# A relational graph layer: 29 and 18 listed chunks instead of 36 and 23, the other twelve gathered by GpSimd

### What is the reference?

```python
h = jnp.maximum(_layernorm(x, axis=-1), 0.0)                  # x: 12500 x 256
hx = jnp.einsum('ni,rio->rno', h, weight)                     # 8 relations, 256 x 256
msg = hx[edge_type, src]                                      # 212500 edges, sorted by dst
agg = jax.ops.segment_sum(msg, dst, num_segments=12500)
out = x + agg * 0.5 ** 0.5 + h_bias + (h @ loop_weight) * 0.5 ** 0.5
```

### Which lines change?

SyncE gets the chunks of three steps in ten instead of three in eight. ScalarE gets a chunk in every fifth step instead of every fourth, in five pieces instead of four. The twelve chunks that are no longer listed fall to GpSimd, which gathers all that is neither listed nor raw (1518 chunks); the order in which the chunks are consumed and all buffers stay as they were.

```diff
     SYNC_K = K // 2
-    SYNC_STEPS = [range(3, STEPS - 1, 8), range(6, STEPS - 1, 8), range(8, STEPS - 1, 8)]
+    SYNC_STEPS = [range(3, STEPS - 1, 10), range(6, STEPS - 1, 10), range(9, STEPS - 1, 10)]
     SCALAR_K = 4
-    SCALAR_STEPS = range(7, STEPS - 1, 4)
-    SCALAR_ROWS = [(0, 32), (32, 64), (64, 96), (96, 128)]
+    SCALAR_STEPS = range(7, STEPS - 1, 5)
+    SCALAR_ROWS = [(0, 32), (32, 56), (56, 80), (80, 104), (104, 128)]
     SYNC_LOAD = 32
```

### Where does the old version spend its time?

How to read it: one execution, slowest core, us unless ns; L and a number is a source line. 1 busy time by engine, 2 the same in 40 slices (tenths; PEclk the granted TensorE clock), 3 DMA queues, 4 the chain that set the end, 5 groups by cost and what they waited for, 6 DMA issues and landing times.

```text
span 3040.8 us, 45674 instructions
## 1 busy us (share of the span) xinstructions
PE 1703.8 (56%) x10568; PEld 1289.0 (42%) x10568; DVE 1301.0 (43%) x4148; ACT 344.9 (11%) x427; POOL 1519.4 (50%) x1610
## 2 busy tenths in 40 slices
PE   0005646746656656655655665665664664665557
PEld 0003534534444544444444444443443543443446
DVE  3354534534434543443433543543443543443443
ACT  2350100100100100100100110110100100110000
POOL 7426545545544544554554554554544544554553
PEclk9997767777877777777776776787787777777778
DMA  7453323323332332332332332332332332332332
GB/s 252 155 208 97 92 80 87 101 79 86 86 88 80 98 90 78 94 95 73 89 86 81 89 99 76 88 100 76 90 89 73 100 89 74 88 98 73 89 91 70
DMA packets 141489, 290.71 MB, mean 96 GB/s; under 512 B 38542, under 2 KB 86026, under 8 KB 138142
## 3 DMA queue, kind: packets, MB, share of 16 engines
q0 software_dynamic: 76896, 210.08, 24.2%
q10 hardware_dynamic: 49922, 54.25, 5.4%
q1 hardware_dynamic: 14396, 23.45, 2.5%
HBM read 262.02 MB, written 25.60 MB: 95 GB/s over the span
## 4 chain that ended last, share of the span: by engine, by line
SPq 57%; issue 35%; DMA 2%; DVE 2%; another core or an unknown queue 2%; PE 1%; ACT 1%; DVEq 0%; ACTq 0%
SPq L361 49%; SPq L356 8%; DMA room<-x 1%; DMA rows<-h_table 1%; DVE stats L639 1%; PE psum L1051 1%; ACT psum L501 1%; PE psum L983 0%; DMA h_table<-room 0%; PE psum L976 0%; DVE mv L646 0%; DVE room L681 0%; DVE unfit_p L710 0%; DVE root L671 0%
## 5 line engine op out<-in xcount | busy, mean ns | idle before, releaser
L435 POOL DMA_INDIRECT rows<-h_table,src_i x1506 | 1426.3, 947 | 1468.9 <-PE psum L1051 799.7
L850 DVE TENSOR_TENSOR room<-room,psum 128x256 f32 x1661 | 694.7, 418 | 1541.9 <-PE psum L1051 843.8
L1051 PE MATMUL psum<-onehot,rows 128*128 128x128 f16 x6260 | 714.8, 242 | 964.8 <-DMA rows<-h_table 482.4
L983 PE MATMUL psum<-w_sb,room 128*128 128x256 f32 x3104 | 1154.4, 495 | 154.4 <-issue 78.1
L1051 PEld LDWEIGHTS psum<-onehot,rows 128*128 128x128 f16 x6260 | 517.5, 109 | 1273.3 <-DMA rows<-h_table 497.4
L983 PEld LDWEIGHTS psum<-w_sb,room 128*128 128x128 f32 x3104 | 676.5, 247 | 250.5 <-issue 112.9
L776 DVE TENSOR_SCALAR onehot<-lane,base_i 128x128 f16<-128x128 f16 x1565 | 432.5, 277 | 68.3 <-DVE room L850 3.2
L524 ACT COPY room<-zeros 128x2048 f32<-128x2048 f32 x94 | 178.4, 1898 | 2306.5 <-DVE result L804 1159.6
L988 PE MATMUL psum<-w_sb,own_hT 128*128 128x256 f32 x384 | 120.3, 395 | 4.0 <-issue 3.9
L1092 PE MATMUL psum<-unfit_p,ones 128*1 128x6 f32 x2 | 0.2, 170 | 194.3 <-DVE room L681 194.3
L424 POOL DMA_INDIRECT raw<-x,src_i x96 | 92.1, 959 | 31.2 <-issue 28.9
(11 more groups left out here) (68 smaller groups left out, 252.8 us busy)
## 6 DMA issues: line engine op xcount, KB each, us to landing
rows<-h_table SPq DMA_DIRECT2D x4608, 1.0 KB
rows<-h_table ACTq DMA_DIRECT2D x2944, 1.0 KB
rows<-h_table,src_i POOLq DMA_INDIRECT x1506
own<-h_table ACTq DMA_DIRECT2D x97, 128.0 KB
own_x<-x ACTq DMA_DIRECT2D x97, 128.0 KB
out<-result ACTq DMA_DIRECT2D x97, 128.0 KB
room<-x SPq DMA_DIRECT2D x12, 1024.0 KB
h_table<-room ACTq DMA_DIRECT2D x12, 1024.0 KB
```

Source lines behind the costliest of these rows:

```text
L435: nc.gpsimd.indirect_dma_start(out=rows[:, q % NB, :], out_offset=None, in_=table[:, :], in_offset=bass.IndirectOffsetOnAxis(ap=src_i[:, c ...
L850: nc.vector.tensor_tensor(window, window, sum_of(c).rearrange("p (a w) -> p a w", w=W), ALU.add).then_inc(added, 1)
L983: nc.tensor.matmul(ps_out[:, 0:D], nodes[:, m, :], w_sb[:, h, r, :], start=(m == 0), stop=False)
L1051: last = nc.tensor.matmul(sum_of(c)[:, h * P:(h + 1) * P], now[:, part * D + h * P:part * D + (h + 1) * P], onehot[:, k, :], start=(part = ...
```

### What were the times without the change?

| what | us |
|---|---|
| median of three runs (3025.04 to 3025.87) | 3025.07 |
| the profiled execution | 3042.55 |
| its span | 3040.8 |
| TensorE matmul busy in it | 1703.8 (56%) |
| VectorE busy | 1301.0 (43%) |
| GpSimd busy | 1519.4 (50%) |
| ScalarE busy | 344.9 (11%) |

### Faster or slower?

Change in run time: -10.3%.

The kernel after took 2716.48 us, the median of ten runs (2707.32 to 2724.43), beside 3025.47 us for the kernel before in runs taken with them: a ratio of 0.8975, 95% interval 0.8952 to 0.8997, or 309 us less. The profiled execution took 2710.64 us, with a span of 2708.8 us.

The account below looks back on a forecast made before the run. SyncE's row DMAs were taken to bound the edge stage: 1897 us during gathers plus 505 us of quiet time give 2400 us, 390 less than 2793; 375 us were taken off, giving 2650 us, range 2560 to 2760.

Parts of the forecast that it names:

- The saving lies under the proportional one: SyncE's row queue: the change eats mostly quiet time, GpSimd's gathers do not shrink; 390 us less instead of the proportional 543.
- The size of that term: SyncE's stage after: 1897 us of gather bursts carry 2570 rows, the other 1140 need 505 us; 2400 us in all.
- SyncE stays the slower of the two; TensorE's floor is 2311 us: Edge stage: TensorE's floor, 2793 less 482 us, is near, but SyncE remains slower; two close rates cost some extra waiting.
- ScalarE's fewer rows ease the queues a little, its later last pieces cost a few us: ScalarE's 640 fewer rows ease the queues; its last piece lands about one step ahead instead of two, costing a few us.
- GpSimd keeps room: GpSimd's gathers: 1518 of them take 1897 us, which leaves GpSimd room.
- The way to the other side: TensorE waits over 24 us in each of ScalarE's 18 chunks, SyncE's rows slow to 0.75 us: about 3040 us; slower: 0.03.

### Why was the prediction right?

The prediction was 2650 us with a range of 2560 to 2760; 2716.5 us were measured, so the direction and the range held and the saving, 309 us, was smaller than the 375 foretold.

**Main cause.** Before the change SyncE's row DMAs set the time of the edge stage: SyncE issued 36 chunks in 2793 us, of which it waited only 37.0 us for buffers, and TensorE waited 482.4 us for single rows. The change takes seven chunks off that queue; it then issued for 2441 us, TensorE's wait fell to 146.0 us, and the span fell by 332 us. With SyncE's seven chunks moved to GpSimd and ScalarE left as it was, the kernel took 0.8964 of the time before (0.8910 to 0.9018); with the whole change it took 0.8975. SyncE's part is the whole gain, to within about half a point.

**"The saving lies under the proportional one."** This was the step that mattered, and it held. In proportion to its chunks SyncE would have needed 2793 x 29 / 36 = 2250 us; it needed 2441, so 191 us of the proportional gain stayed away. They went into what GpSimd's gathers lay on SyncE's queue, the gathers' toll. SyncE's steps of over 0.6 us from one row to the next numbered 1595 before (1681 us) and 1583 after (1673 us), about as many as the 1506 and 1518 gathers; only the quick steps (781 to 504 us) and the loads of offsets (331 to 264 us) shrank. That the gathers cause the long steps was shown by leaving out every second one in the kernel before: the same 4608 rows then went out in 2143 us instead of 2793, with 714 long steps, and the time fell to 0.799 of that before. With every gather kept but only half as long (64 rows instead of 128) the long steps stayed (1514 of them, 1675 us together), so the bytes that the gathers move are not what makes them.

**The size of that term.** The prediction put SyncE's stage at 2400 us, from the rate of one short stretch of the trace, 2.26 rows a us while GpSimd was idle, and from the 1.35 that this leaves for GpSimd's bursts of gathers. Over the whole stage after the change, taking 1.25 us from each gather's start as burst, SyncE got 2439 rows out in 1865 us of bursts, 1.31 a us, and 1273 rows in 576 us of quiet, 2.21 a us. Both rates were a few per cent too high; with 1897 us of bursts foretold instead of 1865, this makes the 41 us that the stage was longer. The same count over the stage before gives 1.32 and 2.31, so in these two traces the quiet rate also fell with the change; why was not found. The toll of a gather is also larger than such rates gave ahead of the runs: 0.86 us for each gather taken away, where 0.53 was expected. Some of it lies outside the bursts so counted: quiet time carried 2.31 rows a us before and 2.56 with half the gathers (traces from two chips).

**The end of the kernel.** The prediction left what follows SyncE's last row as it was. It grew from 37.0 to 56.5 us. The last of SyncE's rows went out 23 us before TensorE came to their chunk; before the change TensorE was waiting for it. Stage and end together are 2441 - 2793 + 56.5 - 37.0 = -332 us in the traces; the medians of the timed runs differ by 309, since each profiled execution lies a little off its median (17 us above before, 6 below after).

**"SyncE stays the slower of the two; TensorE's floor is 2311 us."** This held. With SyncE's rows halved after the change, TensorE waited for none of them, SyncE waited 841.4 us for buffers, and the time was 0.848 of that before, 5 points below the change. That is 2565 of 3025 us, near the 2543 that the floor gives with the 232 us outside SyncE's stage (3025 - 2793). So the change stopped about 150 us short of the next limit.

The prediction left open whether TensorE's 331.4 us of "issue" waits, for which the profile names no releaser, hid more waits for SyncE's rows. They did not: they were 327.3 us after the change and 343.6 us with SyncE's rows halved. With half the gathers they were 46.5 us, and VectorE's "remote" waits, for a releaser that the profile can't name, fell from 533.5 to 66.1 us. So a part of the next limit goes with the gathers too, which is not TensorE's own work; how is open.

**"ScalarE's fewer rows ease the queues a little, its later last pieces cost a few us."** Both were small. With only ScalarE's chunks cut to 18 in five pieces the kernel took 0.9921 of the time before (0.9895 to 0.9948), 0.8% less. On top of SyncE's part no gain is seen (0.8975 against 0.8964). TensorE waited 15.6 us in three waits for ScalarE's rows after the change and in none before; that this eats what the fewer rows give was not tested.

**"GpSimd keeps room."** It did, as far as TensorE's waits for gathered rows go: twelve more gathers left them at 14.6 us.

**The way to the other side** (ScalarE's late pieces costing over 24 us in each of 18 chunks, and SyncE's rows at 0.75 us) did not come: ScalarE's cost 15.6 us in all, and SyncE's rows took 2441 / 3712 = 0.66 us. The 3040 us foretold for that way also don't follow from its prices: rows at 0.75 us give 2784 + 232 = 3016 us.

The Trainium skill's page "DMA: Bandwidth & Descriptors", section "Issuing engines are not separate DMA queues", says that DMAs issued from several engines interleave on the same 16 DMA engines, so that issuing from more engines saves only issue time, usually small beside the DMA itself. That SyncE's issue time was the limit, and not the DMA engines, agrees with the trace: one steady stretch after the change (window, its length, busy us and instructions of TensorE's matmuls, its weight loads, VectorE, ScalarE and GpSimd, granted clock, share of the DMA engines, GB/s) has the DMA engines only 35% busy:

```profile
700.00:1150.00 450.00, 297.13 (x1873) 224.59 (x1872) 216.73 (x689) 48.04 (x54) 259.19 (x274) 0.79 0.35 99
```

"Usually small" does not hold here: with one DMA for each row of 1 KB, SyncE's issue lasted 2441 of 2708.8 us, 0.66 us a row, where in the chain of the kernel before the last row landed 1.19 us after its issue began.

### What carries over to other kernels?

Where an engine's DMA queue issues without a wait while the others wait for what it brings, work taken off that queue shows in the time, even though the profile does not count the engine as busy. Before such work is moved in proportion, split the price of one item into what is its own and what others lay on it: here 1681 of 2793 us were long steps, about as many as the gathers of another engine, and they did not shrink with the number of rows. Count the next limit too: taking half of SyncE's remaining rows away gave only another 5%.

### What did the runs show of the hardware that was not expected?

- Gathers issued by GpSimd hold up SyncE's stream of one-row DMAs, and by their number, not their length: 1506 gathers of 128 rows went with 1595 steps over 0.6 us, 1506 gathers of 64 rows with 1514, and 753 gathers of 128 rows with 714. What in a gather does it was not found.
- With 753 gathers instead of 1506, VectorE's waits for a releaser that the profile can't name fell from 533.5 to 66.1 us and TensorE's "issue" waits from 331.4 to 46.5 us. The cause stays open.
- Gathers of half the rows are hardly shorter on GpSimd (median 902 ns against 946), and the kernel with them was 1.6% slower than with whole ones. Why it was slower stays open.
